# Last expert layer of a twelve-layer network: dense over 64 experts, or sparse by sorted rows

## The edit

For each group every picked (token, expert) pair gets a place in a DRAM buffer of 47 x 128 rows, sorted by expert, each expert's rows starting at a multiple of 128; 47 tiles hold any outcome. The places come from products with a triangular matrix of ones and vector steps. GpSimd scatters the normalised rows to their places (32 indirect DMAs of 128 rows). Each tile of 128 places then belongs to one expert, whose number TensorE loads into a register; the 32 experts of a group have their weights kept in SBUF, 98 KB a partition, and the register picks them. The tile is loaded, transposed, taken through the expert in plain fp32 and stored to a second DRAM buffer; the second group's weights replace the first's while the first group's later tiles run. GpSimd gathers the outputs back (32 indirect DMAs), and VectorE scales and adds them. The row buffers are zeroed by 94 stores of 128 KB each during state_space_kernel_block.

```diff
+                sp.wait_ge(rows_set, 1)
+                for rows in slots_x:
+                    for n in range(GROUP_TILES):
+                        sp.dma_start(rows[n * P:(n + 1) * P, :], zero_rows[:, :]).then_inc(zeroed, 16)
+
+            @block.gpsimd
+            def _(pool):
+                nc.gpsimd.memset(zero_rows[:, :], 0.0).then_inc(rows_set, 1)
...
+GROUP_TILES = 2 * TOK // P + 31
+
+def sparse_experts_block(nc, m, t, zeroed, slots_x, slots_y):
...
+    X, Y, R = 6, 4, 8
...
+        def tile(g, j):
+            return g * GROUP_TILES + j
+
+        def each_tile(stages):
+
+            for g in range(2):
+                for j in range(GROUP_TILES + 3):
+                    for behind, stage in stages:
+                        if 0 <= j - behind < GROUP_TILES:
+                            stage(g, j - behind)
+
+        def tokens():
+            return [(n, k) for n in range(TT) for k in range(2)]
+
+        with engines_block(nc, m) as block:
+
+            @block.sync
+            def _(sp):
+                for buf, name in loads:
+                    sp.dma_start(buf, t[name]).then_inc(loaded, 16)
+                for e in range(NE):
+                    sp.dma_start(w[:, e, :], t["l_experts"][e]).then_inc(w_in[0], 16)
+
+                def load_x(g, j):
+                    n = tile(g, j)
+                    if j == 0:
+                        sp.wait_ge(sent[g], 2 * TT * 16)
+                    if n >= X:
+                        sp.wait_ge(xT_full, n - X + 1)
+                    sp.dma_start(x_in[:, n % X, :], slots_x[g][j * P:(j + 1) * P, :]).then_inc(x_loaded[n % X], 16)
+
+                def store_y(g, j):
+                    n = tile(g, j)
+                    sp.wait_ge(y_ready, n + 1)
+                    sp.dma_start(slots_y[g][j * P:(j + 1) * P, :], y[:, n % Y, :]).then_inc(y_stored[n % Y], 16)
+
+                for g in range(2):
+                    for j in range(min(X, GROUP_TILES)):
+                        load_x(g, j)
+                    for j in range(GROUP_TILES):
+                        store_y(g, j)
+                        if j + X < GROUP_TILES:
+                            load_x(g, j + X)
+                        if g == 0 and 0 <= j - 15 < NE - 1:
+                            sp.dma_start(w[:, j - 15, :], t["l_experts"][NE + j - 15]).then_inc(w_in[1], 16)
+                    if g == 0:
+                        sp.dma_start(w[:, NE - 1, :], t["l_experts"][2 * NE - 1]).then_inc(w_in[1], 16)
+                for k in range(Y):
+                    sp.wait_ge(y_stored[k], 16 * len(range(k, 2 * GROUP_TILES, Y)))
+
+            @block.gpsimd
+            def _(pool):
+                pool.wait_ge(placed, 1)
+                pool.wait_ge(zeroed, 16 * 2 * GROUP_TILES)
+                hold_waits(pool, m)
+                for g in range(2):
+                    for n, k in tokens():
+                        pool.indirect_dma_start(
+                            slots_x[g][:, :], bass.IndirectOffsetOnAxis(ap=places[:, k, n * 2 + g:n * 2 + g + 1], axis=0),
+                            m.xn[:, n, :], None).then_inc(sent[g], 16)
+                for g in range(2):
+                    for k in range(Y):
+                        pool.wait_ge(y_stored[k], 16 * len(range(k, (g + 1) * GROUP_TILES, Y)))
+                    hold_waits(pool, m)
+                    for i, (n, k) in enumerate(tokens()):
+                        u = g * G + i
+                        if u >= R:
+                            pool.wait_ge(added, u - R + 1)
+                        pool.indirect_dma_start(
+                            got[:, u % R, :], None, slots_y[g][:, :],
+                            bass.IndirectOffsetOnAxis(ap=places[:, k, n * 2 + g:n * 2 + g + 1], axis=0)
+                        ).then_inc(fetched[u % R], 16)
+
+            @block.tensor
+            def _(pe):
...
+                chosen_expert = {}
+
+                def turn(g, j):
+                    n = tile(g, j)
+                    pe.wait_ge(x_loaded[n % X], (n // X + 1) * 16)
+                    if n >= 2:
+                        pe.wait_ge(xT_ready, n - 1)
+                    for k in range(KD):
+                        last = nc.tensor.transpose(xT_ps[n % 2][:, k * P:(k + 1) * P], x_in[:, n % X, k * P:(k + 1) * P],
+                                                   m.ident[:, :])
+                    last.then_inc(xT_full, 1)
+                    chosen_expert[n] = pe.value_load(ex[0:1, g, j:j + 1], min_val=0, max_val=NE - 1)
+
+                def up(g, j):
+                    n = tile(g, j)
+                    if j == 0:
+                        pe.wait_ge(w_in[g], NE * 16)
+                    pe.wait_ge(xT_ready, n + 1)
+                    if n >= 2:
+                        pe.wait_ge(h_ready, n - 1)
+                    hold_waits(pe, m)
+                    for k in range(KD):
+                        last = nc.tensor.matmul(gu_ps[n % 2][:, 0:2 * P], xT[:, n % 2, k, :],
+                                                w[:, bass.ds(chosen_expert[n], 1), k * 2 * P:(k + 1) * 2 * P]
+                                                .rearrange("p o n -> p (o n)"), start=(k == 0), stop=(k == KD - 1))
+                    last.then_inc(gu_full, 1)
+
+                def turn_h(g, j):
+                    n = tile(g, j)
+                    pe.wait_ge(h_ready, n + 1)
+                    if n >= 2:
+                        pe.wait_ge(hT_ready, n - 1)
+                    nc.tensor.transpose(hT_ps[n % 2][:, 0:P], h[:, n % 2, :], m.ident[:, :]).then_inc(hT_full, 1)
+
+                def down(g, j):
+                    n = tile(g, j)
+                    pe.wait_ge(hT_ready, n + 1)
+                    if n >= 2:
+                        pe.wait_ge(y_ready, n - 1)
+                    nc.tensor.matmul(y_ps[n % 2][:, 0:D], hT[:, n % 2, :],
+                                     w[:, bass.ds(chosen_expert.pop(n), 1), 4 * P:W].rearrange("p o n -> p (o n)"),
+                                     start=True, stop=True).then_inc(y_full, 1)
+
+                each_tile(((0, turn), (1, up), (2, turn_h), (3, down)))
+
+            @block.scalar
+            def _(act):
...
+                def take_x(g, j):
+                    n = tile(g, j)
+                    act.wait_ge(xT_full, n + 1)
+                    if n >= 2:
+                        act.wait_ge(gu_full, n - 1)
+                    nc.scalar.copy(xT[:, n % 2, :, :], xT_ps[n % 2][:, 0:KD * P].rearrange("p (k n) -> p k n", k=KD)
+                                   ).then_inc(xT_ready, 1)
+
+                def gate(g, j):
+                    n = tile(g, j)
+                    act.wait_ge(gu_full, n + 1)
+                    if n >= 2:
+                        act.wait_ge(h_ready, n - 1)
+                    nc.scalar.activation(silu[:, n % 2, :], gu_ps[n % 2][:, 0:P], ACT.Silu).then_inc(silu_ready, 1)
+
+                def take_y(g, j):
+                    n = tile(g, j)
+                    act.wait_ge(y_full, n + 1)
+                    if n >= Y:
+                        act.wait_ge(y_stored[n % Y], n // Y * 16)
+                    nc.scalar.copy(y[:, n % Y, :], y_ps[n % 2][:, 0:D]).then_inc(y_ready, 1)
+
+                each_tile(((0, take_x), (1, gate), (3, take_y)))
+
+            @block.vector
+            def _(dve):
...
+                for k, (src, out) in enumerate(((logits, one1), (tmp, one2))):
+                    if k:
+                        chain.step(nc.vector.scalar_tensor_tensor(tmp, one1, -FAR, logits, ALU.mult, ALU.add))
+                        chain.step(nc.vector.tensor_reduce(mx[:, :], src, AX.X, ALU.max))
+                    chain.step(nc.vector.tensor_tensor(eq, src, spread(mx), ALU.is_equal))
+                    chain.step(nc.vector.tensor_tensor(eq, eq, ranks, ALU.mult))
+                    chain.step(nc.vector.tensor_reduce(mx[:, :], eq, AX.X, ALU.max))
+                    chain.step(nc.vector.tensor_tensor(out, eq, spread(mx), ALU.is_equal))
+                chain.step(nc.vector.tensor_tensor(both, one1, one2, ALU.add))
...
+                chain.step(nc.vector.tensor_scalar(begun[:, :, :], end, count[:, 0:1], None, ALU.is_le))
+                chain.step(nc.vector.tensor_reduce(expert[:, :], begun[:, :, :], AX.X, ALU.add))
+                nc.vector.tensor_scalar(expert[:, :], expert[:, :], float(NE - 1), None, ALU.min).then_inc(mapped, 1)
...
+                nc.vector.tensor_copy(places[:, :, :], where[:, :, :]).then_inc(placed, 1)
+
+                def gated(g, j):
+                    n = tile(g, j)
+                    dve.wait_ge(silu_ready, n + 1)
+                    if n >= 2:
+                        dve.wait_ge(hT_full, n - 1)
+                    nc.vector.tensor_tensor(h[:, n % 2, :], silu[:, n % 2, :], gu_ps[n % 2][:, P:2 * P],
+                                            ALU.mult).then_inc(h_ready, 1)
+
+                def take_h(g, j):
+                    n = tile(g, j)
```

(182 more changed lines are left out.)

## The program it belongs to

```python
def _moe_group(x2, router_w, wg, wu, wd, top_k):
    logits = x2 @ router_w
    scores = jax.nn.softmax(logits, axis=-1)
    expert_weights, expert_indices = lax.top_k(scores, top_k)
    ...
    xs = x2[tok]
    gate = lax.ragged_dot(xs, wg, group_sizes)
    up = lax.ragged_dot(xs, wu, group_sizes)
    ys = lax.ragged_dot(jax.nn.silu(gate) * up, wd, group_sizes)
    ys = ys * flat_w[order][:, None]
    return jnp.zeros_like(x2).at[tok].add(ys)
x2 = x.reshape(-1, d)
out0 = _moe_group(x2, router_w0, wg0, wu0, wd0, 2)
out1 = _moe_group(x2, router_w1, wg1, wu1, wd1, 2)
out = (out0 * 2 + out1 * 2) / (2 + 2)
```

## Baseline

| | |
|---|---|
| median of three runs | 5553.95 us |
| the profiled execution's time | 5555.54 us |
| its span | 5553.7 us |
| its granted TensorE clock, mean | 0.924 |
| TensorE busy | 4731.3 us (85%) |
| VectorE busy | 3464.6 us (62%) |
| ScalarE busy | 2432.4 us (44%) |
| GpSimd busy | 1181.3 us (21%) |
| HBM read, written | 234.28 MB, 1.05 MB |

### One profiled run, no edit

One profiled execution on the slowest core, in us unless ns is written; L12 is line 12 of the kernel. 1 busy time (PEld: TensorE's weight loads), 2 busy tenths in 40 slices (PEclk: granted clock), 3 DMA queues, 4 the chain that ended last, 5 costly groups with the idle time before them and its releaser, 6 DMA issues. The chain is left out here.

```text
span 5553.7 us, 112118 instructions
## 1 busy us (share of the span) xinstructions
PE 4731.3 (85%) x43892; PEld 3743.7 (67%) x43892; DVE 3464.6 (62%) x5875; ACT 2432.4 (44%) x4113; POOL 1181.3 (21%) x813
## 2 busy tenths in 40 slices
PE   6999999999963479998779999978799999419999
PEld 4677676777731248887468888747678888318888
DVE  4777777777545644443346666645567666686666
ACT  2455454555421214443326666533366666203333
POOL 2343334443342300000201011021111110002222
PEclk9999999999986669999889999988899999759999
DMA  2111111111100024431011111101111111001111
GB/s 61 44 39 44 38 44 38 43 46 38 30 12 14 12 81 112 114 105 39 20 36 39 39 38 39 28 11 35 43 39 38 39 37 37 4 1 51 45 48 44
DMA packets 179162, 231.21 MB, mean 42 GB/s; under 512 B 28452, under 2 KB 150699, under 8 KB 177836
## 3 DMA queue, kind: packets, MB, share of 16 engines
q1 hardware_dynamic: 174924, 214.61, 13.4%
q0 software_dynamic: 3808, 10.45, 1.1%
HBM read 234.28 MB, written 1.05 MB: 42 GB/s over the span
## 5 line engine op out<-in xcount | busy, mean ns | idle before, releaser
L534 POOL TENSOR_TENSOR b_e_sum<-b_e_sum,b_e 128x1024 f32<-128x1024 f32 (+1 forms) x176 | 422.5, 2401 | 741.9 <-ACT b_e L740 741.9
L1247 DVE TENSOR_REDUCE b_max_parts<-b_maxima 128x4 f32<-128x1024 f32 (+1 forms) x448 | 497.8, 1111 | 112.1 <-PE b_maxima L1089 101.9
L839 DVE TENSOR_TENSOR b_eL<-b_e,b_eH 128x1024 fp32r<-128x1024 f32 (+1 forms) x208 | 444.6, 2138 | 120.5 <-ACT b_eH L743 119.1
L1216 ACT ACTIVATE b_e<-b_scores 128x1024 f32<-128x1024 f32 (+1 forms) x416 | 405.1, 1022 | 149.9 <-PE b_scores L1110 149.8
L1259 DVE TENSOR_TENSOR b_e_of_both<-b_e 128x1024 f32<-128x1024 f32 x192 | 235.3, 1225 | 278.8 <-ACT b_e L1216 278.8
L740 ACT ACTIVATE b_e<-b_pair 128x1024 f32<-128x1024 f32 (+1 forms) x208 | 212.9, 1024 | 434.3 <-PE b_pair L603 434.2
L792 DVE TENSOR_REDUCE b_max_parts<-b_pair 128x1 f32<-128x1024 f32 (+1 forms) x256 | 252.1, 987 | 212.6 <-PE b_pair L577 212.6
L603 PE MATMUL b_pair<-b_qH,b_kHX 128*128 128x512 f32 (+1 forms) x832 | 346.4, 416 | 5.4 <-DVE b_qS L807 2.6
L1062 PE MATMUL b_kv<-b_cX,b_w_hi 128*128 128x256 f32 (+1 forms) x896 | 259.8, 301 | 94.6 <-ACT b_values L1202 72.2
L1106 PE MATMUL b_scores<-b_q_of_pair,b_keys 32*128 32x128 f32 x6656 | 314.1, 300 | 8.8 <-ACT b_e L1216 7.5
L180 PE MATMUL b_proj<-w_out,feat_T 128*128 128x256 f32 (+1 forms) x528 | 145.1, 422 | 189.2 <-PEq L87 189.2
(11 more groups left out here) (488 smaller groups left out, 13732.5 us busy)
## 6 DMA issues: line engine op xcount, KB each, us to landing
b_raw<-in_ctx_tiles_dram SPq DMA_DIRECT2D x192, 256.0 KB, 2.8
b_raw<-in_ctx_tiles_dram SPq DMA_DIRECT2D x208, 224.0 KB, 2.5
b_w<-in_l_experts_dram SPq DMA_DIRECT2D x64, 384.0 KB, 3.0
b_ctx_for_stats<-in_ctok_dram SPq DMA_DIRECT2D x96, 193.0 KB, 2.5
b_ctx_tok<-in_ctok_dram SPq DMA_DIRECT2D x96, 192.0 KB, 2.7
b_xT<-in_ctxT_dram SPq DMA_DIRECT2D x48, 256.0 KB
b_ctx_bf<-in_ctxT_dram POOLq DMA_DIRECT2D x17, 400.2 KB, 4.8
b_w<-in_i_experts_dram SPq DMA_DIRECT2D x17, 384.0 KB, 3.1
```

Source lines behind the costliest of these rows:

```text
L534: nc.gpsimd.tensor_tensor(es[0:KT[n], u, :], es[0:KT[n], u, :], e[0:KT[n], s, :], ALU.add).then_inc(es_added, 1)
L839: nc.vector.tensor_tensor(eL[r, s, :], e[r, s, :], eH[r, s, :].bitcast(F32), ALU.subtract).then_inc(eL_ready, 1)
L1216: nc.scalar.activation(e[0:n, s, o, :].rearrange("p (c r n) -> p r c n", c=KD, r=PAIRS), Q[0:n, :, o, :, :], ACT.Exp).then_inc(exp_done, 1)
L1247: nc.vector.tensor_reduce(mx[:, half * 4:half * 4 + 4, (v + ahead) % VISITS], M[:, :, :].rearrange("p x (y n) -> p (x y) n", y=2)[:, :, 0: ...
```

## Measured

Run time went down by 5.0%.

The changed kernel took 5275.82 us (median of four runs, 5269.44 to 5283.81) against 5556.68 us before, a ratio of 0.950 (95% interval 0.9476 to 0.9525): faster by 5%. Its profiled execution has a span of 5268.5 us, 285.2 us under that of before.

What follows compares the result with a forecast made beforehand. The prediction took the kernel as bound by TensorE in the dense expert loop. Loop start 5040, tiles 263, between groups 10, zeros 7 and tail 35 summed to 5355 us, range 5280 to 5460.

Steps and rivals of the forecast that it cites:

- I put a tile at 2.8 us, so 94 tiles take 263 us: Sparse loop: TensorE work, a semaphore hop in each step and the register load make 2.8 us per 128-row tile, 263 us in all.
- 1.6 to 2.2 us of products and transposes: TensorE's part of each tile: three transposes, two products and one more of 256 columns, 1.6 to 2.2 us.
- a semaphore hop in each step: Waits between engines in each tile, counted with the register load in the 2.8 us per tile; no separate price.
- the 300 GB/s: Most that DMA can move, from 45 GB/s at a share of 0.15; 12.6 MB of kept weights then take 42 us.
- The register load, priced blind: Loading the expert number in TensorE's queue, counted in every tile's 2.8 us without a price of its own.
- Zeros under the vector work, 7 us allowed: Zeroing the row buffers: 12.3 MB in 41 us under 53 us of vector work; smaller rows may add 7 us.
- Head: start of the loop forecast 65.5 us behind the gate load: Before the first tile: places, then sixteen scatters, with the loop starting near 5040 us.
- The places were ready 35 us behind it, as forecast (33.5): Routing ahead of the loop: about 35 more vector steps, some seven at 0.69 us, put the places at about 5008 us.
- The sixteen scatters, priced at 1.5 us each: GpSimd's scatters before the first tile: each half the 3.0 us a weight load takes to land, 24 us together.
- Between the groups 10 us forecast: Drain and refill of the loop between the two expert groups, 10 us.
- Tail 35 us forecast: Behind the loop: last store, sixteen gathers at 1.5 us, last add and output, 35 us.
- The way to the other side: Low TensorE clock, tiles serialised to 5 us or more, scatters and gathers 3 us each: about 5600 us; slower had chance 0.04.

## Looking back

### Why the prediction missed, and what the change did

The forecast was 5355 us, 5280 to 5460, faster with a chance of 0.94. The direction was right; the time, 5275.82 us, lies 79 us under the forecast and 4 us under the range. A tile is 128 rows sorted to one expert. Below, the head runs from the layer's first load (the gate weights) to the first transposes of a tile, the loop from ScalarE's first eviction of an output tile out of PSUM to its last, and the tail from there to the end.

**The main cause of the gain is the number of passes of 128 rows through an expert.** Before, all eight tiles of tokens went through all 64 experts, 512 passes in 543 us (5006.3 to about 5549), 1.06 us each with TensorE always busy. The changed kernel makes 94 passes in about 200 us, 2.1 us each, and pays 60 us ahead of them, 14 us between the groups and 32.5 us behind. No run changed the form of the products alone, but a pass became dearer, not cheaper, so the gain lies in their number and not in the plain fp32 products. The layer falls from 579.2 to 305.4 us. That the loop is paid by the tile was shown by cutting 22 of the 94 tiles: it lost 42.2 us, 1.92 us a tile, and the kernel took 5228.18 us (ratio 0.9424). This part of the forecast, that 543 us of the path give way to a much shorter loop with a visible head and tail, held.

**The step that failed: "I put a tile at 2.8 us, so 94 tiles take 263 us".** I had 1.6 to 2.2 us of products and transposes and added a semaphore hop in each step and the register load. Measured, from the first transpose to the last eviction and without the time between the groups, a tile took 2.1 us and 94 of them 199 us: 64 us of the miss of 87 us against the profiled span. What did not belong in the sum is the hops and the register load as a price of every tile. The stages of four different tiles are interleaved, so the hops lie under other tiles' products: a tile undisturbed is 0.87 + 0.11 + 0.43 + 0.22 = 1.63 us of TensorE. Transposes cost half of what a product costs per column. The register load is hidden as long as TensorE's queue runs ahead (the next two paragraphs). That the products' part came out near 1.63 us is in part luck: I took single records for prices (434 and 301 ns for a product, 291 ns for a transpose; three of each give 1.8 to 2.2 us, not 1.6), where a product is two overlapping records that together take 0.43 us of the pace at full clock, and a transpose is one that takes 0.11 us. The 434 ns are a mean over a stretch of mixed clock (0.67), not the low clock's price.

**What the tile costs beyond 1.63 us is late rows.** The load of a tile's rows is issued only behind the store of the tile six before. When that tile's product is done TensorE has two tiles, 3.3 us, before it needs the rows. ScalarE's eviction takes 0.38 us of them and the issue of the store 0.36 us, which leaves 2.5 us, and the load lands in just 2.5 us by the median over the layer and in 3.5 us from 5035 to 5130 us, mostly beside the weight loads. In the kernel with 22 tiles fewer, whose loop is otherwise the same, rows that landed less than 0.6 us before their transposes already cost the register load (34 tiles, 0.90 us at the median between transposes and products); rows that landed earlier did not (36 tiles, 0.22 us). So the ring really left about 1.9 us. With twelve buffers instead of six and nothing else the kernel took 5236.63 us (ratio 0.9443, 0.9428 to 0.9459), the loop 163.0 instead of 204.5 us, and TensorE was busy 45.42 of 46 us while DMA moved 376 GB/s, weights and rows together. Those 41.5 us are most of the 46 us that 94 tiles took beyond 1.63 us each. So neither bandwidth nor the register load by itself held the tiles. The rate also exceeds the 300 GB/s that the forecast, scaling up a stretch with a DMA share of 0.15, took for the most there is. (The Trainium skill, "DMA: Bandwidth & Descriptors", Anatomy of one DMA, gives GpSimd's transfers a fixed 2.0 us plus the bytes over 436 GB/s, from which I estimate 2.3 us for 128 KB. The traces show 2.5 us from issue to landing for SyncE's loads, close to it, and 4.6 us where the queues are full, which is what the ring must cover.)

**The register load, priced blind, costs only where rows are late.** With a constant in its place, and the addressing by register gone with it, the profiled loop took 185.6 instead of 204.5 us. The idle time of TensorE's weight loads in front of the products fell from 28.7 to 0.5 us, while the wait of its transposes for rows grew from 15.6 to 25.2 us. The times themselves (0.948, 0.9464 to 0.9496) do not tell this kernel from the changed one. With twelve buffers and the register load in, that idle time is 1.3 us. So late rows are the cause, and most of what they cost in the changed kernel shows up behind the transposes, at the register load, and not as a wait for rows.

**Zeros under the vector work, 7 us allowed: nothing.** The row buffers are zeroed while VectorE makes the convolution kernel of the layer before. DMA's share from 4800 to 4860 us rose from 0.02 to 0.45 (0.79 from 4785 to 4832 us, while the stores ran), and from the last input load to the next block's first load it took 52.3 us against 52.7 before.

```profile
4784.60 0.43 SPq L2228 DMA_DIRECT2D b_cim<-in_k_cim_dram  x1
4785.08 46.51 SPq L2232 DMA_DIRECT2D slots_x<-zero_rows  x94
4836.94 0.34 SPq L2344 DMA_DIRECT2D w_out<-in_k_w_dram  x1
```

**Head: start of the loop forecast 65.5 us behind the gate load, measured 59.8.** The places were ready 35 us behind it, as forecast (33.5). The sixteen scatters, priced at 1.5 us each from half a landing, 24 us in all, went out one every 1.28 us and had landed 22.6 us behind the places; the first rows took another 2.2 us. The forecast's 5008 and 24 make 5032 and not the 5040 of its sum, and those 8 us, for which it names nothing, more than cover the miss here. The first scatters:

```profile
4999.02 1.09 POOL L3148 DMA_INDIRECT slots_x<-xn_tok,b_places  x1 [157.91 <-DVE b_places L3321]
...
5001.72 0.97 POOL L3148 DMA_INDIRECT slots_x<-xn_tok,b_places  x1 [0.30 <-issue]
```

**Between the groups 10 us forecast, 13.8 measured** (15.5 less one tile). The second group's first rows are issued only behind the last store, and behind weights:

```profile
5131.73 0.43 SPq L3125 DMA_DIRECT2D slots_y<-b_y  x1
5132.20 0.43 SPq L3137 DMA_DIRECT2D b_w<-in_l_experts_dram  x1
5132.74 3.40 SPq L3120 DMA_DIRECT2D b_x_in<-slots_x  x6
```

With the second group's weights left out the distance between the groups' last and first output shrank by 4.8 us, from 15.8 to 11.0 us.

**Tail 35 us forecast, 32.5 measured.** The chain goes from the last eviction over its store to the sixteen gathers, one every 1.26 us, then the last landing and add:

```profile
5235.66 0.38 ACT b_y L3257
5236.06 1.70 DMA slots_y<-b_y
...
5238.53 0.95 POOL b_got L3159
5239.48 0.30 issue
...
5257.40 2.76 DMA b_got<-slots_y,b_places
5260.19 0.48 DVE x_tok L3343
```

The sum by terms against the profiled span: 64 us the tile, 7 the zeros, 6 the head, 2.5 the tail, 11.4 the earlier start of the layer, less 3.8 for the time between the groups: 87 us, the whole of 5355 less 5268.5. The 11.4 us of the earlier start belong to no term of mine and are scatter. The range was missed by only 4 us, so on which side of its bound the time fell is chance; the tile, at 2.8 us instead of 2.1, is what took it there. The way to the other side (the low clock throughout, 5 us a tile) did not come: TensorE's granted clock was 0.97 and 1.00 in the two groups' windows.

### What to carry to other kernels

Price a software-pipelined loop by its busiest engine alone, then ask of each ring of buffers whether the time between issue and need covers the landing time under the traffic beside it; a share of DMA near 0.9 is no proof that bandwidth binds. A ring is one number to change, and here it was worth 41 us of the layer by the traces, some 32 us by the times. When an idle stretch is put down to an engine that had long been done, look for an instruction the profile does not show as busy, such as a register load, and remember that here such a cost appeared only when the queue had run dry. Taking out what the idle time points at then moves part of it elsewhere; the cause is what emptied the queue.

### What the hardware showed that I had not expected

- DMA at a share of 1.04 moved 376 GB/s of mixed 1 KB and 3 KB rows, and TensorE lost 0.6 of 46 us beside it.
- A register load in TensorE's queue added nothing between transposes and products (0.22 us apart) while the queue ran ahead, and about 0.6 us more in most tiles whose rows had come late or just in time (0.9 us apart, against 0.27 us with a constant in its place).
- Indirect DMAs of 128 rows of 1 KB went out one every 1.27 us (scatter) and 1.26 us (gather), with medians of 2.4 and 2.8 us to landing, not far from plain stores (1.9 us) and loads (2.5 us) of the same size.
- 94 stores of 128 KB were issued in 46.5 us under a busy VectorE, which was not slowed.
